# Grouped-query cross-attention on eight cores: ScalarE places half of the high key parts, the second queries are copied earlier, the first maxima use a score bank, round 0 starts three rows earlier

## The chip, the cores and the metric

One Trainium2 chip, one program on eight NeuronCores without communication. Each core computes 512 query rows of one batch element (two cores to an element). The metric is the device time in microseconds of one execution, that of the slowest core. Engines: TensorE (PE, matrix products), VectorE (DVE), ScalarE (ACT), GpSimd (POOL), and SyncE (SP), which issues nearly all transfers.

## The reference

```python
q = hidden_state @ Wq + bq
k = encoder_hidden_state @ Wk + bk
v = encoder_hidden_state @ Wv + bv
q = q.reshape(b, l, KVH, GROUPS, HD).transpose(0, 2, 3, 1, 4)
k = k.reshape(b, s, KVH, HD).transpose(0, 2, 1, 3)
v = v.reshape(b, s, KVH, HD).transpose(0, 2, 1, 3)
scores = jnp.einsum('bkgld,bksd->bkgls', q, k) * scale
scores = scores + encoder_attention_mask[:, :, None, :, :]
attn = jax.nn.softmax(scores, axis=-1)
out = jnp.einsum('bkgls,bksd->bkgld', attn, v)
out = out.transpose(0, 3, 1, 2, 4).reshape(b, l, H)
x = out @ Wo + bo + hidden_state
mu, var = x.mean(-1), x.var(-1)
return (x - mu) * jax.lax.rsqrt(var + EPS) * gamma + beta
```

Four batch elements, 1024 positions, width 1024, 8 key groups of 4 heads of dimension 32, everything in fp32. The mask is zero in the given data.

## The kernel before

**Numbers in two parts.** Products run on operands of reduced precision, so each fp32 operand is split into a high part (a copy by ScalarE) and a low part (the difference, by VectorE), and a product is the sum of high x high, high x low and low x high. For scores the three terms are one product: q_stack holds 96 partitions (q high, q high, q low) for each head, k_stack 96 (k high, k low, k high) for each key group. The projections leave q_out_hi, q_out_lo, k_out_hi and k_out_lo in tiles of 128 partitions (four heads, or four groups, of 32), so the stacks are filled by copies from SBUF to SBUF, 32 partitions each: three for each of the 8 groups of keys (stack_k, L287 to L293) and 12 for each group of queries (stack_q, L295 to L303). SP issues them in one queue. k_out_hi is 128 x 2 x 1024: groups 0 to 3 are in its first half, 4 to 7 in its second.

**Stages.** 1. Keys and the first queries are projected while inputs come in. 2. The second queries are projected, then the values (L429 to L440): eight tiles of 128 positions, 24 products each. Between them TensorE puts rows of query scores (score_q, L398): a row is one head and 128 queries against all 1024 keys, two products into one of two score banks, sc_q[0] and sc_q[1] in turn; VectorE takes its maximum (maximum, L803) in one instruction. A group of queries has 16 rows. In this stage the rows are given by V_ROWS: none in tiles 0 and 1, three in each of tiles 2 to 7, that is 16 of the first group and 2 of the second. 3. turn_max (L415) transposes the 16 maxima of a group, ScalarE (read_max, L647) and VectorE (low_max, L822) write their negative in two parts to neg_max_t, and SP stores it as two further partitions of q_stack (store_max, L305), so that key scores come with the maximum subtracted. 4. The third group of queries is projected in quarters of 6 products (q_terms, L359). Two quarters stand ahead of round 0, with rows of scores after each by Q2_ROWS. 5. Eight rounds x of eight steps s (L515 to L549): four key scores (score_k, L453), their exponentials (ScalarE), the products with the values of the step before (times_v), a quarter of a later query projection in some steps, and rows of query scores of the next group, by ROWS_AT. LEAD is how many rows of the next group are done when a round begins: 7. POOL and VectorE add exponentials for the sums. 6. The output projection and the normalization.

**What orders the passage.** The order on each engine is the order of the code, all waits are semaphores. score_q's first row of a group waits for its 12 copies and the group's keys, every row for the maximum of the row before last in the same bank. In the first group the maxima are turned in misc, half of the bank pair out_misc, which the third query projection uses too, so q_terms(2, 0) waits for max_ready (L366). In the later groups they are turned in sc_q[1], and the second row of the next group waits for it (L408). Two tiles overlap in memory with others: the second wq_hi buffer lies on k_out_hi, so ScalarE's split_wq(2) (L587) waits for all copies of keys (L593), and VectorE takes the low part at its place behind value tile 5 (L898); one of the maximum's scrap tiles lies on k_out_lo, so VectorE's row 13 waits for copies (L814). SP's order from the first keys on:

```python
stack_k(0); load_wq(2); stack_k(1); load_mask(3)
sp.wait_ge(wv_lo_done, 1); sp.wait_ge(k_out2, 4)
stack_k(2); stack_k(3); stack_q(1); load_wq(3); store_max(0)
```

A sum of the mask's absolute values decides by a flag whether the rounds add the mask; ScalarE sums eight pieces (sum_mask, L630), TensorE (L448) and VectorE (L902) make one number of them.

## Time and profile before

| what | us |
|---|---|
| median of 3 runs | 387.27 (386.67 to 389.91) |
| the profiled execution, its own time | 388.15 |
| its span, slowest core (6) | 386.4 |
| spans of the other cores | 380.3 to 384.3 |
| TensorE busy, core 6 | 360.9 (93%) |
| VectorE / ScalarE / POOL busy | 297.0 / 196.4 / 224.2 |

The profile shows one execution, on the core that took longest unless another is named. A row of a timeline has the start from the span's beginning, the time, the engine, the line of the kernel, the instruction, its output and inputs, how many were merged, and in brackets how long the engine was idle ahead of it and what ended that. Matrix products overlap, so their times are longer than their distances. PEclk is the granted clock of TensorE as a share of full speed (2.4 GHz).

### The profile page before, as it was taken

How to read it: one execution, taken by the hardware profiler on the slowest of the kernel's cores; microseconds unless marked ns; L12 is line 12 of the kernel's file. 1: busy time of each engine (PE TensorE's matmuls, PEld its weight loads, DVE VectorE, ACT ScalarE, POOL GpSimd, SP SyncE). 2: the span in 40 equal slices, each digit the busy share in tenths (PEclk: the TensorE clock that was granted, in tenths of full speed). 3: DMA queues.
4: the chain of work that ended last, by engine and by line, in shares of the span. 5: the costliest groups of instructions: out<-in, count | busy, mean ns of one | idle time of the engine just before them, and what ended most of it. 6: DMA issues, size and time to landing. Idle time of an engine off the chain costs nothing.

```text
span 386.4 us, 5135 instructions; the slowest of 8 cores (380.3 to 386.4 us)
## 1 busy us (share of the span) xinstructions
PE 360.9 (93%) x1826; PEld 221.5 (57%) x1826; DVE 297.0 (77%) x432; ACT 196.4 (51%) x356; POOL 224.2 (58%) x93
## 2 busy tenths in 40 slices
PE   2999999878989999999999999999899999999992
PEld 2868999655546546544654653654444343478881
DVE  2685589754867996998899799797797547994974
ACT  4666421103665665666666556556575796521000
POOL 0000700000599799799799979979968949960000
PEclk9999999869999999999999999999899999999997
DMA  6999698400130040032013003002495230000121
GB/s 191 281 296 313 191 233 199 117 3 2 35 104 0 4 134 2 3 75 64 1 37 102 0 6 79 2 2 68 113 293 209 71 150 0 2 0 2 55 109 54
DMA packets 16173, 34.78 MB, mean 90 GB/s; under 512 B 3472, under 2 KB 5008, under 8 KB 15888
## 3 DMA queue, kind: packets, MB, share of 16 engines
q1 hardware_dynamic: 16144, 34.42, 30.5%
q8 instruction: 14, 0.23, 0.3%
q14 instruction: 15, 0.12, 0.1%
HBM read 22.75 MB, written 2.10 MB: 64 GB/s over the span
## 4 chain that ended last, share of the span: by engine, by line
PE 58%; SPq 15%; DVE 15%; issue 6%; DMA 4%; ACT 1%; DVEq 0%
PE sc_k L464 12%; PE sc_q L411 12%; PE out_misc L475 11%; PE out_misc L374 8%; SPq L303 8%; DVE junk L818 5%; SPq L293 4%; PE sc_q L555 3%; DMA x_raw<-xT 3%; PE out_misc L555 3%; PE sc_k L555 3%; PE sc_q L389 2%; DMA q_stack<-q_out_lo 2%; DVE wo_hi L868 1%; PE out_misc L488 1%
## 5 line engine op out<-in xcount | busy, mean ns | idle before, releaser
L742 POOL TENSOR_TENSOR probs<-probs 128x1024 f32<-128x1024 f32 x84 | 204.8, 2458 | 79.5 <-PE out_misc L475 63.1
L818 DVE CUSTOM_DVE_ANT_0 junk<-sc_q,mask_q 128x1024 bf16<-128x1024 f32 x122 | 145.3, 1219 | 40.8 <-PE sc_q L411 38.0
L669 ACT ACTIVATE probs<-sc_k 128x512 f32<-128x512 f32 x236 | 128.4, 597 | 85.9 <-PE sc_k L464 85.5
L411 PE MATMUL sc_q<-k_stack,q_stack 96*128 96x512 f32 x256 | 79.7, 413 | 6.7 <-DMA q_stack<-q_out_lo 2.9
L464 PE MATMUL sc_k<-q_stack,k_stack 98*128 98x512 f32 x236 | 84.7, 435 | 1.0 <-ACT probs L669 1.0
L464 PEld LDWEIGHTS sc_k<-q_stack,k_stack 98*128 98x128 f32 x236 | 40.1, 190 | 61.7 <-ACT probs L669 54.9
L475 PE MATMUL out_misc<-probs,v_sb 128*32 128x512 f32 x512 | 68.8, 609 | 0.1
L411 PEld LDWEIGHTS sc_q<-k_stack,q_stack 96*128 96x128 f32 x256 | 47.3, 196 | 22.9 <-DVE row_max L818 7.3
L735 POOL MEMSET k_stack<- 2x8192 f32 x1 | 6.9, 6933 | 40.4 <-DVE wv_lo L796 40.4
L859 DVE TENSOR_TENSOR probs<-probs 128x1024 f32<-128x1024 f32 x14 | 25.0, 1822 | 5.0 <-PE out_misc L475 5.0
L475 PEld LDWEIGHTS out_misc<-probs,v_sb 128*32 128x32 f32 x512 | 10.1, 108 | 20.2 <-issue 19.7
L374 PE MATMUL out_misc<-x_hi,wq_hi 128*128 128x512 f32 x48 | 19.5, 405 | 1.8 <-DVE neg_max_t L825 1.8
L389 PE MATMUL sc_q<-ctx_hi,wk_hi 128*128 128x512 f32 x32 | 13.5, 421 | 7.3 <-ACT ctx_hi L620 7.3
L374 PE MATMUL out_misc<-x_lo,wq_hi 128*128 128x512 f32 x48 | 19.4, 405 | 0.0
L374 PE MATMUL out_misc<-x_hi,wq_lo 128*128 128x512 f32 x48 | 19.4, 404 | 0.0
L768 DVE TENSOR_TENSOR wq_lo<-wq_raw,wq_hi 128x1024 fp32r<-128x1024 f32 x8 | 16.6, 2072 | 2.1 <-ACT wq_hi L596 2.0
L596 ACT ACTIVATE wq_hi<-wq_raw 128x1024 fp32r<-128x1024 f32 x8 | 8.5, 1060 | 17.6 <-DMA k_stack<-k_out_hi 15.6
L729 ACT ACTIVATE std<-mv,eps 128x1 f32<-128x1 f32 x4 | 1.2, 296 | 31.2 <-DVE mv L968 31.2
L790 DVE TENSOR_TENSOR ctx_lo<-ctx_raw,ctx_hi 128x512 fp32r<-128x512 f32 x16 | 10.8, 691 | 6.5 <-ACT ctx_hi L620 6.5
L555 PE MATMUL sc_q<-over_probs,k_stack 128*128 128x512 f32 x60 | 14.1, 392 | 0.3 <-DVE over_probs L875 0.3
L620 ACT ACTIVATE ctx_hi<-ctx_raw 128x512 fp32r<-128x512 f32 x16 | 10.1, 632 | 7.3 <-DMA ctx_raw<-ctxT 6.9
L389 PE MATMUL sc_q<-ctx_hi,wk_lo 128*128 128x512 f32 x32 | 13.2, 412 | 0.0
(113 smaller groups left out, 469.8 us busy)
## 6 DMA issues: line engine op xcount, KB each, us to landing
ctx_raw<-ctxT SPq DMA_DIRECT2D x16, 256.0 KB, 9.0
wq_raw<-wq SPq DMA_DIRECT2D x8, 512.0 KB, 3.7
q_stack<-q_out_hi SPq DMA_DIRECT2D x64, 64.0 KB, 2.0
wo_raw<-wo SPq DMA_DIRECT2D x8, 512.0 KB, 9.5
x_raw<-xT SPq DMA_DIRECT2D x4, 512.0 KB, 10.0
mask_q<-mask SPq DMA_DIRECT2D x4, 512.0 KB, 12.1
q_stack<-q_out_lo SPq DMA_DIRECT2D x32, 64.0 KB, 2.0
k_stack<-k_out_hi SPq DMA_DIRECT2D x16, 128.0 KB, 3.4
```

What stands on the lines that cost most here:

```text
L303: sp.dma_start(f32(q_stack[m % 3][row * D:(row + 1) * D, h]), f32(part[h * D:(h + 1) * D])).then_inc(q_loaded[m % 3], 16)
L374: last = nc.tensor.matmul(q_bank(m), (wq_hi, wq_lo)[w][wq_slot(m)][:, k], a[:, k], start=n == 0, stop=n == len(terms) - 1)
L389: nc.tensor.matmul(bank[2 * m + f], w[:, k, m * P:(m + 1) * P], ctx_hi[:, k, keys], start=k == 0 and n == 0, stop=False)
L411: last = nc.tensor.matmul(sc_q[r % 2][:, f * CH:(f + 1) * CH], q_stack[x % 3][0:R3, h, t * P:(t + 1) * P], k_stack[0:R3, x, f * CH:(f + 1) ...
L464: nc.tensor.matmul(k_bank(x, s, h), k_stack[0:R, x, s * P:(s + 1) * P], q_stack[x % 3][0:R, h], start=True, stop=True).then_inc(k_scored, 1)
L475: last = nc.tensor.matmul(out_ps[h * D:(h + 1) * D], v_sb[:, s, x * D:(x + 1) * D], probs[:, s, h], start=s == 0, stop=s == ST - 1, tile_p ...
L555: last = nc.tensor.matmul(tiles[t][:, cols], o_split[:, g, a, rows], (wo_first, wo_second)[w][g][:, cols], start=g == 0 and i == 0, stop=g ...
L669: nc.scalar.activation(probs[:, s, h], k_bank(x, s, h), ACT.Exp).then_inc(exp_done, 1)
L742: nc.gpsimd.tensor_tensor(flat(to)[:, cols], flat(tile)[:, cols], flat(to)[:, cols], ALU.add).then_inc(key_added, 1)
L768: nc.vector.tensor_tensor(wq_lo[wq_slot(m)][:], wq_raw[:], f32(wq_hi[wq_slot(m)][:]), ALU.subtract).then_inc(wq_lo_done, 1)
L818: nc.vector.tensor_tensor_reduce(out=(early_junk if early and r % 2 else junk[r % 2])[:], in0=sc_q[r % 2][:], in1=mask_q[:, t], scale=1.0, ...
L859: nc.vector.tensor_tensor(flat(ST - 1)[:, cols], flat(ST - 2)[:, cols], flat(ST - 1)[:, cols], ALU.add).then_inc(pair_added, 1)
```

## The change

In the text "second queries" are the queries of group 1, "rows" are rows of query scores.

1. Copies into k_stack. The high parts of groups 4 to 7 (8 copies) are no longer transfers; ScalarE writes them with eight activations of 32 x 1024, between its part of the second queries and its second mask sum. The low parts of groups 1 and 5, 2 and 6, 3 and 7 are one transfer each. Semaphores are set up anew for it: groups 0 to 3 wait for two high copies of their own, 4 to 7 for k_placed, each for its low copy. split_wq(2) waits for the eight high transfers and the eight activations; VectorE's row 13 waits for the low copies of sets 0 to 3.
2. SP's order. The copies of the second queries come behind those of key groups 0 and 1; the rest of the key copies come behind them.
3. The first maxima are turned in sc_q[1], like all others. The second row of the second queries waits for max_ready, the third query projection does not. The product of the mask's sums stands eight value products into the last value tile; VectorE does low_max(0) and the reduction ahead of the last value tile's addition.
4. Q2_ROWS has one row after each quarter in place of 3 and 2, LEADS is 4 for round 0, and round 0 has 19 rows: three in step 0, two in step 4 instead of one in each.

```diff
-ROWS_AT = [(1, 3, 2, 2, 1, 2, 2, 3)] * 5 + [(1, 3, 2, 2, 1, 3, 2, 2), (1, 2, 2, 2, 2, 0, 0, 0), (0,) * 8]
-LEAD = 7
+ROWS_AT = [(3, 3, 2, 2, 2, 2, 2, 3)] + [(1, 3, 2, 2, 1, 2, 2, 3)] * 4 + [(1, 3, 2, 2, 1, 3, 2, 2), (1, 2, 2, 2, 2, 0, 0, 0), (0,) * 8]
+LEADS = [4] + [7] * (NX - 1)
...
-Q2_ROWS = (3, 2)
+Q2_ROWS = (1, 1)
...
-        k_loaded = sems("k_loaded", 4)
+        k_hi_loaded, k_lo_loaded, k_placed = sems("k_hi_loaded", 4), sems("k_lo_loaded", 5), sem("k_placed")
...
-        K_SETS = ((0, 1), (1, 4), (4, 6), (6, 8))
-        K_SET_OF = [i for i, (a, b) in enumerate(K_SETS) for _ in range(a, b)]
+        K_LO_SETS = ((0,), (1, 5), (2, 6), (3, 7), (4,))
+        K_LO_SET_OF = {g: i for i, groups in enumerate(K_LO_SETS) for g in groups}
...
-            def stack_k(i):
-
-                first, end = K_SETS[i]
-                for g in range(first, end):
-                    at = g * D % P
-                    for row, part in enumerate((k_out_hi, k_out_lo, k_out_hi)):
-                        sp.dma_start(f32(k_stack[row * D:(row + 1) * D, g]), f32(part[at:at + D, g * D // P])).then_inc(k_loaded[i], 16)
+            def stack_k_hi(g):
+
+                at = g * D % P
+                for row in (0, 2):
+                    sp.dma_start(f32(k_stack[row * D:(row + 1) * D, g]), f32(k_out_hi[at:at + D, 0])).then_inc(k_hi_loaded[g], 16)
+
+            def stack_k_lo(i):
+
+                first, halves = K_LO_SETS[i][0], len(K_LO_SETS[i])
+                at, m = first * D % P, first * D // P
+                to = k_stack[D:2 * D, first:first + 4 * halves - 3:4]
+                sp.dma_start(f32(to), f32(k_out_lo[at:at + D, m:m + halves])).then_inc(k_lo_loaded[i], 16)
...
-            stack_k(0)
+            stack_k_hi(0)
+            stack_k_lo(0)
             load_wq(2)
-            stack_k(1)
-            load_mask(3)
             sp.wait_ge(wv_lo_done, 1)
             sp.wait_ge(k_out2, 4)
-            stack_k(2)
-            stack_k(3)
+            stack_k_hi(1)
+            stack_k_lo(1)
+            load_mask(3)
             stack_q(1)
+            for i in range(2, 4):
+                stack_k_hi(i)
+            for i in range(2, 5):
+                stack_k_lo(i)
             load_wq(3)
...
                     pe.wait_ge(wq_lo_done, m + 1)
-                    if m == 2:
-                        pe.wait_ge(max_ready, 1)
-                    elif m > 2:
+                    if m > 2:
...
-                elif r == 1 and x > 1:
+                elif r == 1 and x > 0:
                     pe.wait_ge(max_ready, x)
...
-                nc.tensor.transpose(max_bank(x)[0:MAX_WIDE, 0:P], row_max[:, start:start + MAX_WIDE], ident[:]).then_inc(max_turned, 1)
+                nc.tensor.transpose(sc_q[1][0:MAX_WIDE, 0:P], row_max[:, start:start + MAX_WIDE], ident[:]).then_inc(max_turned, 1)
...
+                    if t == ST - 1 and n == CT - 1:
+                        pe.wait_ge(v_added, 6)
+                        pe.wait_ge(ones_set, 1)
+                        pe.wait_ge(mask_summed, NC * TT)
+                        nc.tensor.matmul(out_ps[0:D, 0:TT * NC], ones[:], mask_abs[:], start=True, stop=True).then_inc(mask_met, 1)
                     if t == ST - 1 and n == 2 * CT - 1:
-                        pe.wait_ge(v_added, 6)
                         pe.wait_ge(consts_set, 2)
                         pe.wait_ge(consts_in, 48)
                         turn_max(0)
-                        pe.wait_ge(ones_set, 1)
-                        pe.wait_ge(mask_summed, NC * TT)
-                        nc.tensor.matmul(out_ps[0:D, 0:TT * NC], ones[:], mask_abs[:], start=True, stop=True).then_inc(mask_met, 1)
...
                 elif m == 2:
-                    for i, (first, end) in enumerate(K_SETS):
-                        act.wait_ge(k_loaded[i], 48 * (end - first))
+                    for loaded in k_hi_loaded:
+                        act.wait_ge(loaded, 32)
+                    act.wait_ge(k_placed, 8)
...
             q_out(1)
+            act.wait_ge(k_out1, 4)
+            act.wait_ge(wv_lo_done, 1)
+            for g in range(4, NX):
+                at = g * D % P
+                for row in (0, 2):
+                    nc.scalar.activation(k_stack[row * D:(row + 1) * D, g], f32(k_out_hi[at:at + D, 1]), ACT.Copy).then_inc(k_placed, 1)
...
                 if (x, r) == (0, EARLY_ROWS + 1):
-                    for i in range(2):
-                        dve.wait_ge(k_loaded[i], 48 * (K_SETS[i][1] - K_SETS[i][0]))
+                    for i in range(4):
+                        dve.wait_ge(k_lo_loaded[i], 16)
...
                 rows("v", t, 1)
+                if t == ST - 1:
+                    low_max(0)
+                    dve.wait_ge(mask_met, 1)
+                    nc.vector.tensor_reduce(mask_sum[:], out_ps[0:D, 0:TT * NC], AX.X, ALU.add).then_inc(flag_step, 1)
                 dve.wait_ge(v_projected, t + 1)
```

SP's queue between the first group's keys and the next wq, before (names: q_stack_61 is the stack of the second queries; 32x1024 is the size of a copy):

```order
L293 DMA k_stack<-k_out_hi 32x1024
L313 DMA mask_q<-mask 128x1024
L293 DMA k_stack<-k_out_hi 32x1024 [waits k_out2,wv_lo_done]
L293 DMA k_stack<-k_out_lo 32x1024
L293 DMA k_stack<-k_out_hi 32x1024 x2
...
L293 DMA k_stack<-k_out_hi 32x1024
L303 DMA q_stack_61<-q_out_hi 32x512 [waits q_out2]
L303 DMA q_stack_61<-q_out_hi 32x512 x7
L303 DMA q_stack_61<-q_out_lo 32x512 x4
L265 DMA wq_raw<-wq 128x1024 [waits wq_lo_done]
```

The same place on SP after the change:

```order
L261 DMA wq_raw<-wq 128x1024 [waits wq_lo_done]
L287 DMA k_stack<-k_out_hi 32x1024 [waits k_out2,wv_lo_done]
L287 DMA k_stack<-k_out_hi 32x1024
L294 DMA k_stack<-k_out_lo 32x2x1024
L314 DMA mask_q<-mask 128x1024
L304 DMA q_stack_61<-q_out_hi 32x512 [waits q_out2]
L304 DMA q_stack_61<-q_out_hi 32x512 x7
L304 DMA q_stack_61<-q_out_lo 32x512 x4
L287 DMA k_stack<-k_out_hi 32x1024 x4
L294 DMA k_stack<-k_out_lo 32x2x1024 x2
L294 DMA k_stack<-k_out_lo 32x1024
```

The 12 copies of the second queries had all 24 key copies ahead of them and have six now; seven key copies moved behind them.

TensorE from the row ahead of the turned maxima to the third query projection, before (ident is the identity of the transpose, wv_lo the values' weights, wq_hi_83 those of the third queries):

```order
L411 MATMUL sc_q<-k_stack,q_stack_61 128x512 [waits q_maxed,k_loaded1,q_loaded1]
L411 MATMUL sc_q<-k_stack,q_stack_61 128x512
L419 MATMUL out_misc<-ident,row_max 80x128 [waits consts_in,q_maxed,consts_set,v_added]
L448 MATMUL out_misc<-mask_abs,ones 32x8 [waits mask_summed]
L436 MATMUL sc_k<-wv_lo,ctx_hi 128x256
...
L411 MATMUL sc_q<-k_stack,q_stack_61 128x512 [waits q_maxed]
L411 MATMUL sc_q<-k_stack,q_stack_61 128x512
L374 MATMUL out_misc<-x_hi,wq_hi_83 128x512 [waits max_ready,wq_lo_done]
```

The same place on TensorE after the change:

```order
L418 MATMUL sc_q<-k_stack,q_stack_61 128x512 [waits k_hi_loaded1,q_maxed,k_lo_loaded1,q_loaded1]
L418 MATMUL sc_q<-k_stack,q_stack_61 128x512
L426 MATMUL sc_q<-ident,row_max 80x128 [waits q_maxed,consts_in,consts_set]
L443 MATMUL sc_k<-wv_lo,ctx_hi 128x256
...
L418 MATMUL sc_q<-k_stack,q_stack_61 128x512 [waits q_maxed,max_ready]
L418 MATMUL sc_q<-k_stack,q_stack_61 128x512
L377 MATMUL out_misc<-x_hi,wq_hi_83 128x512 [waits wq_lo_done]
```

The wait for max_ready moved from the projection to the row of scores ahead of it; the product of the mask's sums left this place for one eleven products earlier.

## Rows read from the trace of the kernel before

**Rows 1.** Table of cores: span and mean granted clock

```profile
core 5: 381.7 us, clock 0.990
core 6: 386.4 us, clock 0.977
```

**Rows 2.** Stretches of core 6, columns as in the first row

```profile
core 6: us, PE busy (x) PEld busy (x) DVE busy (x) ACT busy (x) POOL busy (x), PEclk, DMA share, GB/s
52.00:56.00 4.00, 4.00 (x30) 3.73 (x29) 3.83 (x6) 0.00 (x0) 0.00 (x0) 1.00 0.99 228
70.00:80.00 10.00, 7.19 (x35) 5.63 (x35) 6.23 (x11) 1.32 (x2) 0.00 (x0) 0.83 0.33 92
80.00:90.00 10.00, 8.67 (x24) 6.26 (x24) 4.96 (x12) 0.00 (x0) 0.00 (x0) 0.66 0.01 3
```

**Rows 3.** Core 6, TensorE in order of time: start, us, instruction

```profile
66.83 0.63 PE L411 MATMUL sc_q<-k_stack,q_stack 96*128 96x512 f32 x2
...
68.25 0.63 PE L411 MATMUL sc_q<-k_stack,q_stack 96*128 96x512 f32 x2
...
71.54 0.63 PE L411 MATMUL sc_q<-k_stack,q_stack 96*128 96x512 f32 x2
...
74.88 1.05 PE L411 MATMUL sc_q<-k_stack,q_stack 96*128 96x512 f32 x2 [1.76 <-DMA q_stack<-q_out_lo]
...
80.71 0.47 PE L374 MATMUL out_misc<-x_hi,wq_hi 128*128 128x512 f32 x1 [1.76 <-DVE neg_max_t L825]
...
89.55 0.63 PE L464 MATMUL sc_k<-q_stack,k_stack 98*128 98x512 f32 x2
```

**Rows 4.** Core 6, SP's queue in order of time: start, us

```profile
48.41 0.51 SPq L293 DMA_DIRECT2D k_stack<-k_out_hi  x1
...
64.67 6.22 SPq L303 DMA_DIRECT2D q_stack<-q_out_hi  x8
70.92 2.49 SPq L303 DMA_DIRECT2D q_stack<-q_out_lo  x4
```

**Rows 5.** Chain that ended last, core 6: start, us, what

```profile
72.83 2.01 DMA q_stack<-q_out_lo
...
80.37 0.20 DVE neg_max_t L825
...
96.39 0.47 PE sc_q L411 x2
96.87 1.38 PE out_misc L374 x6
```

**Rows 6.** Core 5, TensorE in order of time

```profile
68.56 0.63 PE L411 MATMUL sc_q<-k_stack,q_stack 96*128 96x512 f32 x2
...
73.88 0.63 PE L411 MATMUL sc_q<-k_stack,q_stack 96*128 96x512 f32 x2
...
78.61 0.47 PE L374 MATMUL out_misc<-x_hi,wq_hi 128*128 128x512 f32 x1 [1.76 <-DVE neg_max_t L825]
...
85.06 0.63 PE L464 MATMUL sc_k<-q_stack,k_stack 98*128 98x512 f32 x2
```

**Rows 7.** ScalarE, core 6: a group by form, then an instruction of the timeline

```profile
L624 ACT ACTIVATE wv_hi<-wv_raw 128x2048 fp32r<-128x2048 f32 x1 | 1.9, 1918 | 1.4 <-DMA wv_raw<-wv 1.4
...
66.48 1.06 ACT L596 ACTIVATE wq_hi<-wq_raw 128x1024 fp32r<-128x1024 f32 x1 [15.56 <-DMA k_stack<-k_out_hi]
```

**Rows 8.** Core 6, VectorE in order of time

```profile
67.58 1.23 DVE L768 TENSOR_TENSOR wq_lo<-wq_raw,wq_hi 128x1024 fp32r<-128x1024 f32 x1
...
72.48 1.22 DVE L818 CUSTOM_DVE_ANT_0 junk<-sc_q,mask_q 128x1024 bf16<-128x1024 f32 x1
...
104.25 2.32 DVE L768 TENSOR_TENSOR wq_lo<-wq_raw,wq_hi 128x1024 fp32r<-128x1024 f32 x1
```

**Rows 9.** Waits, core 6, 48 to 145 us: in total, times, longest

```profile
PE sc_q L411 <- DMA q_stack<-q_out_lo: 2.7, 2, 1.8
...
PE sc_q L411 <- DVE row_max L818: 1.6, 4, 0.6
```

More of the change, by code:

```diff
@@ L91, in ahead @@
 def ahead(x, s):
-    at = [LEAD + sum(ROWS_AT[x][:s]) + r for r in range(ROWS_AT[x][s])]
+    at = [LEADS[x] + sum(ROWS_AT[x][:s]) + r for r in range(ROWS_AT[x][s])]
     return [(x + 1 + a // ROWS, a % ROWS) for a in at if x + 1 + a // ROWS < NX]
@@ L242, in wide @@
             return at == start if first else at >= start
-        def max_bank(x):
-            return misc if x == 0 else sc_q[1]
         def scaled(x):
@@ L402, in score_q @@
                     pe.wait_ge(q_loaded[x % 3], ring(x, 3, 192))
-                    first, end = K_SETS[K_SET_OF[x]]
-                    pe.wait_ge(k_loaded[K_SET_OF[x]], 48 * (end - first))
+                    i = K_LO_SET_OF[x]
+                    pe.wait_ge(k_lo_loaded[i], 16)
+                    if x < 4:
+                        pe.wait_ge(k_hi_loaded[x], 32)
+                    else:
+                        pe.wait_ge(k_placed, 2 * (x - 3))
                     if x == 0:
                         pe.wait_ge(k_out2, 4)
-                elif r == 1 and x > 1:
+                elif r == 1 and x > 0:
                     pe.wait_ge(max_ready, x)
@@ L650, in read_max @@
                     act.wait_ge(nm_loaded[(x - 2) % 3], ring(x - 2, 3, 32))
-                nc.scalar.activation(neg_max_t[max_rows(x), 0], max_bank(x)[max_rows(x), 0:P], ACT.Copy, scale=-1.0).then_inc(max_high, 1)
+                nc.scalar.activation(neg_max_t[max_rows(x), 0], sc_q[1][max_rows(x), 0:P], ACT.Copy, scale=-1.0).then_inc(max_high, 1)
             def load_mask(n):
@@ L824, in low_max @@
                 dve.wait_ge(max_high, x + 1)
-                nc.vector.scalar_tensor_tensor(neg_max_t[max_rows(x), 1], max_bank(x)[max_rows(x), 0:P], -1.0,
+                nc.vector.scalar_tensor_tensor(neg_max_t[max_rows(x), 1], sc_q[1][max_rows(x), 0:P], -1.0,
                                                f32(neg_max_t[max_rows(x), 0]), ALU.mult, ALU.subtract).then_inc(max_ready, 1)
@@ L898, in _ @@
                     split_wq(2)
-            low_max(0)
-            dve.wait_ge(mask_met, 1)
-            nc.vector.tensor_reduce(mask_sum[:], out_ps[0:D, 0:TT * NC], AX.X, ALU.add).then_inc(flag_step, 1)
             dve.wait_ge(flag_step, 1)
```

## Prediction

> **What bounds the kernel now.** I read five views, in this order. First the table of cores: the reported time is that of the slowest, core 6 with a span of 386.4 us, while core 5 ends at 381.7 [rows 1]. Before any stall is priced, one has to ask which cores share it. Next the stretches of core 6: TensorE is busy 7.19 and 8.67 of 10 us between 70 and 90 us, and there its granted clock is 0.83 and 0.66, where 1.00 stands at 52 to 56; that is, part of the stretch runs at 1.2 instead of 2.4 GHz [rows 2]. This is the passage from the value projection to round 0. Later TensorE is hardly ever idle, so what is saved here is kept to the end.
>
> Third, TensorE's own instructions there [rows 3]. Up to 68.25 a row of query scores and eight value products come every 1.42 us (66.83 to 68.25). The first row of the second queries could follow the row of 71.54 by the same 1.42, at 72.96. It starts at 74.88; the q_stack copy ends the idle time of 1.76 us. At 80.71 there is another 1.76 us, until neg_max_t is there. The first key scores of round 0 come at 89.55. Fourth, SP's queue [rows 4]: from 48.41 it issues 21 copies into k_stack and one mask load, and only at 64.67 the 12 copies of the second queries, until 73.41; the last takes 2.01 us to land [rows 5]. Fifth, core 5 [rows 6]: it has the same passage at full clock, from its second queries at 73.88 to its key scores at 85.06, 11.18 us against 14.67 on core 6. So about 3.5 us of core 6's lag is clock.
>
> The slowest profiled core has 386.4, the execution reports 388.15: 1.75 us lie around the span. The median shown, 387.27, is 0.9 below that execution; I sum against the execution and leave the 0.9 in the range.
>
> **SP's part.** Copies into k_stack fall from 24 to 13: eight of high parts go to ScalarE, and eight of low parts become five (groups 1 to 3 go with 5 to 7, two in a copy; 0 and 4 go alone). Ahead of the second queries SP now has 2 + 1 copies and the mask load, then the 12. The 22 issues from 48.41 to 64.67 took 0.74 us each [rows 4], so 16 take 11.8: issued by 60.2, landed by 62.3, where they are wanted at 72.96. That wait is gone with 10 us to spare, and what is late next is the first maxima, below.
>
> Behind them SP has four more high copies (by 20 x 0.74 = 14.8, at 63.2) and then the low ones of groups 2, 6, 3 and 7 (by 64.7). Two things hang on these. ScalarE's third wq split writes over k_out_hi and waits for the last high copy: today it starts at 66.48 after 15.56 us of idle time [rows 7]; that is 1.8 after the last key copy was issued; by that it can start at 65.0. VectorE takes its difference at 67.58 [rows 8] and is in time if ScalarE starts by 66.4. On core 6 nothing changes by it, on cores where it came later a little is won. VectorE's maximum of row 13 now waits for the low copies of groups 3 and 7, 64.7 + 2.0 = 66.7, before 70.0, when it is wanted (67.58 plus 1.23 for the difference and 1.22 for row 12). I take both as hidden; uncovered, each microsecond late costs one, since VectorE and through two score banks TensorE stand behind it.
>
> The rule that speaks against this part is in the Trainium skill, "Trainium Kernel Development and Optimization", Key Constraints: transfers of all queues share the same 16 DMA engines, so that another queue saves issue time alone. The row bears it out as far as it goes: the engines are 0.99 busy at 52 to 56 us, moving 228 GB/s [rows 2]. By bytes the transfers up to the second queries are 2.3 MB (wq, mask, 0.5 of keys, 0.8 of queries), 10.1 us at 228 GB/s, against 11.8 by issues; either way they are in time.
>
> **ScalarE's copies.** Eight of 32 x 1024. The trace has no such form. A copy of 128 x 1024 takes 1.06 us, one of 128 x 2048 1.92 [rows 7]. My bounds are a quarter of the first, 0.27, if time went by elements, and the second, 1.92; I take 1.06, the row with the same length in each partition. That is 8.5 us, and the mask sums behind it move by as much, in an idle time of 15.56 us that begins at 50.9: ScalarE is free again at 59.4, and it costs nothing. At 1.92 it would be 66.3, just in time.
>
> **The first maxima.** They are turned in sc_q[1] now, not in misc. So the third query product no longer waits for max_ready, and the second row of the second queries does. VectorE's order also changes: low_max comes ahead of the last value tile. In core 6's time: the maximum of row 15 ends at 73.71 [rows 8], the turn follows about 0.15 later (0.4 after TensorE has done row 0: an idle bit that is partly there on other cores today). VectorE has the maximum of the new row until 74.92 (1.22), then low_max, and 0.34 from its start TensorE goes on (80.37 to 80.71) [rows 3, 5]: 75.26. Its eight value products were done at 74.8, so 0.45 us is lost in place of 1.76. After that come row, product, row, product, row, with 0.47 for a row of scores and 1.38 for a quarter of six query products [rows 5]: 3 x 0.47 + 2 x 1.38 = 4.2, key scores at 79.45. The stored maxima, with two issues of 0.62 [rows 4] and a landing of 2.01, are in q_stack at 78.5, in time by 1 us. Saved: 89.55 - 79.45 = 10.1.
>
> **Three rows into round 0.** The two quarters now carry one row each instead of 3 and 2, so round 0 has 19 rows instead of 16. TensorE pays them there: 3 x 0.47 = 1.4. VectorE's 3 x 1.22 = 3.7 must fit. TensorE's waits today, from 48 to 145 us, are 1.6 us for maxima and 2.7 for query copies, of which 1.76 is the one above, so 0.9 is in round 0 [rows 9]. Walking both engines through the new order I find row 14 of the second queries waiting some 0.7 (VectorE first has the 2.32 us difference of wq [rows 8]) and the turn of the second maxima some 0.6; against 0.9 for the third queries' copies and about half of the 1.6 for maxima today. I take zero net, with -1 and +2 as bounds (below the +3.7 that it would be with none of it hidden).
>
> **Sum.** Core 6: 386.4 - 10.1 + 1.4 = 377.7. Core 5 by the same steps: from its row 13 at 68.56 [rows 6] the same 11.2 us (68.25 to 79.45) give 79.76 instead of 85.06, so 381.7 - 5.3 + 1.4 = 377.8. The other six, by the same steps, come out at or under these two. Core 5's and core 6's tails from the first key scores are 296.6 and 296.85. Slowest core 377.8, plus 1.75: **379.5 us**. The gain reported, 8.7 us, is that of core 6; core 5 gains only 4.
>
> **Rivals.** *The low clock stays.* For it: two or three short waits remain in the same place (0.4 and 0.4 us, and a small one for row 14), and core 6 fell to 1.2 GHz after such a place. Against: core 5 had 1.76 us of idle time at 78.61 [rows 6] and shows no fall. Price: the 3.5 us of core 6: 383.0. By the Trainium skill, "TensorE: Matmul & The Clock Gate", Part 1, the low level is the default and activity lifts it, so any remaining gap counts against the clock; the row of core 5 at 78.61 shows a gap that did not.
>
> *VectorE sets round 0.* For it: it gets 3.7 us more in a round where it already makes TensorE wait [rows 9]. Against: TensorE's own 1.4 is in the sum, and VectorE has no pair sums and no norms to do in this first round. Price: all 3.7: 383.2.
>
> *The copies of ScalarE hold the split (slower).* Place: split of wq behind the eight copies, VectorE in order behind it, TensorE at row 14. It bites from 1.92 us a copy, ends level with before at 1.92 + 7.8 / 8 = 2.9, and at 3.4 us a copy the time is 391.3. For it: no row shows a copy that shifts partitions; against it: three times the row of that length.
>
> *The change does not do what it says*, because maxima, not query copies, held the cores: core 5 had no copy wait at all. Then only the second wait of 1.76, less the new 0.4, goes: on core 5 381.7 - 1.4 = 380.3, and with 1.75 a time of 382.0.
>
> **Chances.** The forecast 0.68 with its own range 377.5 to 381.3; low clock 0.12; VectorE 0.10; only the maxima 0.07; copies 0.03. About 1% (3.9 us) is what a measurement of this kernel can tell from no change, so faster is below 383.4. The first and the fourth are below it, of the second and third, at 383.0 and 383.2, two thirds: 0.68 + 0.07 + 0.15 = 0.90, which I lower to 0.87, since two rivals can come together; 0.10 same; 0.03 slower. The range is 376.8 to 383.3: below, a round 0 that gives back its -1 and the 0.9 of the median; above, the two rivals at 383 and a little.
>
> **What would show it.** Right: second queries' copies issued by about 60 us; no idle time for a q_stack copy at the first of their rows; a wait of 0.3 to 0.6 us for neg_max_t ahead of the second; granted clock 1.00 from 70 to 90 us; first key scores 79 to 80 us; eight ScalarE copies of about 1.06 us; spans of all cores within 3 us. Wrong: clock below 0.9 in 70:90 (first rival), over 3 us of TensorE's idle time between 80 and 110 us (second), a split of wq after 68 us (third), key scores later than 82 us.

## The result and the profile after

The changed kernel takes 383.08 us (median; 382.16 to 385.05) against 387.27: a ratio of 0.9895, interval 0.9854 to 0.9936. That is 4.2 us or 1.1% faster, inside the range, 3.6 us above the forecast of 379.5 and 0.2 below the range's upper end of 383.3. Of the forecast gain of 8.7 us about half came. A further execution of 423.09 us, in which the four cores of one die had a mean clock of 0.81 to 0.87, is left out of the comparison. The profiled execution has 382.19 us. The table of cores of the changed kernel, whose lines answer to [rows 1]:

```profile
core 0: 380.4 us, clock 0.984
core 1: 377.2 us, clock 0.997
core 2: 377.2 us, clock 0.997
core 3: 380.2 us, clock 0.985
```

The slowest core is now core 0 with 380.4, where 377.8 was forecast. Cores 1 and 2 reach 377.2. So there are two groups again, as before, and they differ in clock. Core 6, the slowest before, went from 386.4 to 378.7; core 0, the slowest now, only from 381.9 to 380.4. TensorE on core 0 in order of time, the places that answer to [rows 3] (start, us, instruction, in brackets the idle time before it and what ended it):

```profile
71.61 0.63 PE L418 MATMUL sc_q<-k_stack,q_stack 96*128 96x512 f32 x2
...
73.39 0.63 PE L418 MATMUL sc_q<-k_stack,q_stack 96*128 96x512 f32 x2
73.95 0.28 PE L426 MATMUL sc_q<-ident,row_max 128*80 128x128 f32 x1
...
75.69 0.73 PE L418 MATMUL sc_q<-k_stack,q_stack 96*128 96x512 f32 x2 [0.52 <-DVE neg_max_t L840]
...
79.95 0.63 PE L472 MATMUL sc_k<-q_stack,k_stack 98*128 98x512 f32 x2
...
82.82 0.63 PE L418 MATMUL sc_q<-k_stack,q_stack 96*128 96x512 f32 x2
85.77 1.22 PE L418 MATMUL sc_q<-k_stack,q_stack 96*128 96x512 f32 x2 [2.32 <-DVE row_max L833]
86.79 1.05 PE L472 MATMUL sc_k<-q_stack,k_stack 98*128 98x512 f32 x2
```

Both waits of 1.76 us of [rows 3] are gone: the first row of the second queries follows without idle time for a copy, and ahead of the second stand 0.52 us. The first key scores are issued at 79.95. But the third row of step 0 of round 0 waits 2.32 us for a maximum, a wait that the prediction does not have. Behind it the same matmuls take 1.22 and 1.05 us instead of 0.63: the clock. The stretches of core 0, then those of core 1, answering to [rows 2] (columns as there):

```profile
70.00:80.00 10.00, 9.46 (x53) 7.61 (x53) 8.15 (x19) 1.22 (x2) 0.00 (x0) 1.00 0.15 51
80.00:90.00 10.00, 7.68 (x28) 4.05 (x27) 4.84 (x8) 3.26 (x6) 0.00 (x0) 0.76 0.01 2
70.00:90.00 20.00, 17.14 (x79) 11.66 (x79) 12.99 (x27) 4.47 (x8) 0.00 (x0) 0.88 0.08 27
```

```profile
80.00:90.00 10.00, 7.79 (x37) 5.05 (x36) 5.51 (x9) 4.34 (x8) 0.00 (x0) 1.00 0.01 2
```

From 70 to 80 us TensorE is busy 9.46 of 10 us (before 7.19, core 6). From 80 to 90 the granted clock is 0.76 on core 0, 0.83 to 0.90 on cores 3, 4, 5 and 6, and 1.00 on cores 1, 2 and 7, though the wait stands on all eight, with 2.00 to 2.53 us. Cores 3 and 4 lose 1.4 us more later, where their clock is 0.83 from 270 to 280 us; cores 3, 5 and 6 of the kernel before show the same 0.83 in the same stretch. On core 1, with the clock at 2.4 GHz throughout, it reads:

```profile
85.70 0.74 PE L418 MATMUL sc_q<-k_stack,q_stack 96*128 96x512 f32 x2 [2.21 <-DVE row_max L833]
86.28 0.63 PE L472 MATMUL sc_k<-q_stack,k_stack 98*128 98x512 f32 x2
```

What VectorE does at that time on core 0, where TensorE waits for its maximum:

```profile
80.30 1.23 DVE L833 CUSTOM_DVE_ANT_0 junk<-sc_q,mask_q 128x1024 bf16<-128x1024 f32 x1 [0.63 <-PE sc_q L418]
81.45 0.08 DVE L833 DVE_READ_ACCUMULATOR2_ANT row_max<- 128x1 f32 x1
84.49 1.22 DVE L833 CUSTOM_DVE_ANT_0 junk<-sc_q,mask_q 128x1024 bf16<-128x1024 f32 x1 [2.95 <-issue]
85.64 0.08 DVE L833 DVE_READ_ACCUMULATOR2_ANT row_max<- 128x1 f32 x1
```

The row that it takes at 84.49 was issued on TensorE at 80.42. VectorE was free from 81.53 and waited for nothing that the profile shows: "issue". (On cores 1, 2, 5 and 7 the same gap, 2.72 to 2.79 us, is put down to TensorE's row, which was done there too: a label can hide such a gap.) The chain of waits has the same place in finer steps (start, us, what):

```profile
80.97 0.21 DVEq L956
...
81.28 0.07 DVEq L957
...
81.54 2.80 issue
84.34 0.02 DVEq L79
```

L956 of the changed kernel is the load of the mask flag into a register, L957 the branch on it: VectorE's program for rounds 0 to 7 stands twice, once with the mask's addition and once, behind Else, without. The mask is zero, so Else is run. Its first instruction comes 2.80 us behind the branch. The same pause stands in the kernel before, on core 6:

```profile
91.72 0.08 DVE L818 DVE_READ_ACCUMULATOR2_ANT row_max<- 128x1 f32 x1
93.99 1.23 DVE L818 CUSTOM_DVE_ANT_0 junk<-sc_q,mask_q 128x1024 bf16<-128x1024 f32 x1 [2.18 <-issue]
```

There TensorE had two quarters behind it in which five rows were scored, step 0 asked for one row more, and nobody waited for the pause.

### The profile page after: what moved, and what is told of

It reads as the page before. It is cut to its first block, busy times and chain, and to the rows that moved or that the text cites. A ratio compares the mean times of both kernels' runs of the same rounds, so it can differ in the third digit from the quotient of the medians.

```text
span 380.4 us, 5142 instructions; the slowest of 8 cores (377.2 to 380.4 us)
## 1 busy us (share of the span) xinstructions
PE 356.9 (94%) x1826; PEld 219.2 (58%) x1826; DVE 295.7 (78%) x432; ACT 204.8 (54%) x364; POOL 225.3 (59%) x93
## 4 chain that ended last, share of the span: by engine, by line
PE 67%; DVE 15%; issue 6%; SPq 6%; DMA 4%; ACT 1%; DVEq 0%
PE sc_q L418 13%; PE sc_k L472 12%; PE out_misc L483 11%; PE out_misc L377 8%; DVE junk L833 5%; SPq L304 4%; PE out_misc L443 3%; PE sc_q L563 3%; DMA x_raw<-xT 3%; PE out_misc L563 3%; PE sc_k L563 3%; PE sc_k L443 3%; PE sc_k L377 2%; PE sc_q L392 2%; DVE wo_hi L883 1%
## 5 line engine op out<-in xcount | busy, mean ns | idle before, releaser
L418 PE MATMUL sc_q<-k_stack,q_stack 96*128 96x512 f32 x256 | 77.7, 404 | 6.7 <-DVE row_max L833 4.0
L418 PEld LDWEIGHTS sc_q<-k_stack,q_stack 96*128 96x128 f32 x256 | 46.2, 191 | 21.1 <-DVE row_max L833 7.5
L874 DVE TENSOR_TENSOR probs<-probs 128x1024 f32<-128x1024 f32 x14 | 24.2, 1762 | 5.0 <-PE out_misc L483 5.0
L563 PEld LDWEIGHTS sc_q<-over_probs,k_stack 128*128 128x128 f32 x60 | 11.2, 188 | 3.1 <-DVE over_probs L890 0.8
```

What stands on the lines that cost most here:

```text
L418: last = nc.tensor.matmul(sc_q[r % 2][:, f * CH:(f + 1) * CH], q_stack[x % 3][0:R3, h, t * P:(t + 1) * P], k_stack[0:R3, x, f * CH:(f + 1) ...
L563: last = nc.tensor.matmul(tiles[t][:, cols], o_split[:, g, a, rows], (wo_first, wo_second)[w][g][:, cols], start=g == 0 and i == 0, stop=g ...
L874: nc.vector.tensor_tensor(flat(ST - 1)[:, cols], flat(ST - 2)[:, cols], flat(ST - 1)[:, cols], ALU.add).then_inc(pair_added, 1)
```

## The experiments

To compare the cores of different kernels I use three times of a core: A, the turn of the first maxima (73.95 above); K, the first key scores; B, the turn of the second maxima, late in round 0. A itself lies anywhere between 73.7 and 76.9 us in kernels with the same work ahead of it (the fifth experiment, whose copies hold A, apart). One reason is the clock far ahead of it: in the profiled executions of all eight experiments the granted clock is 0.81 to 0.98 from 10 to 40 us on every core, in those of the kernel before and of the changed kernel 1.00. So A is left out of the comparison, and absolute times of these executions are up to some 2 us later for a reason that is not the edit. Before: K - A 10.3 to 14.0, B - A 30.8 to 34.5, end - A 305.7 to 310.7 (median of the cores 307.8). After: K - A 6.0 on every core, B - A 29.3 or 29.4 on the three cores with a full clock (1, 2, 7; called the clean cores), 30.9 to 31.2 on cores 3 to 6 and 32.3 on core 0; end - A 303.1 to 306.4 (median 304.8).

The theory is that VectorE's branch pauses it on entering round 0, that the three rows in step 0 made TensorE wait for that, and that the low clock follows the wait. The rivals are that three rows in a step are too many for VectorE anyway, and that the clock falls whatever the wait.

The first four ran beside the kernel before at 388.38 us, the last four at 388.02. Ratios are to these.

**One row in step 0, three in steps 2 and 3.** The branch stays, fewer rows follow it:

```diff
-ROWS_AT = [(3, 3, 2, 2, 2, 2, 2, 3)] + ...
+ROWS_AT = [(1, 3, 3, 3, 2, 2, 2, 3)] + ...
```

> Round 0's 19 rows are spread (1, 3, 3, 3, 2, 2, 2, 3) over its steps instead of (3, 3, 2, 2, 2, 2, 2, 3); all else as changed. Theory (VectorE stands still for some 3 us when it enters the rounds behind the flag, and three rows in step 0 make TensorE wait for it): the wait of 2.3 us ahead of the third row of step 0 is gone, the granted clock from 80 to 90 us is back at 1.00, the second maxima are turned at about 102 us instead of 106.3, and the time is 378 to 380 us. Rival (the three more rows in round 0 are simply too much for VectorE, wherever they stand): the wait only moves into steps 1 to 4, the turn is at 105 us or later, the time within 1 us of the changed kernel's 383. Second rival (the low clock comes from the short waits ahead of the rounds, at 75 us): the clock stays below 0.9 from 80 to 90 us.

Measured: 382.58 us, ratio 0.9871 (0.9833 to 0.9909); the granted clock from 70 to 130 us is 1.00 on all eight cores; B - A 29.6 or 29.7 on each, end - A 303.1 to 304.6 (median 303.2). The waits of TensorE on core 0:

```profile
85.97 0.99 PE L472 MATMUL sc_k<-q_stack,k_stack 98*128 98x512 f32 x2 [0.33 <-ACT probs L684]
...
95.47 0.73 PE L418 MATMUL sc_q<-k_stack,q_stack 96*128 96x512 f32 x2 [1.02 <-DVE row_max L833]
...
100.25 0.73 PE L418 MATMUL sc_q<-k_stack,q_stack 96*128 96x512 f32 x2 [1.03 <-DVE row_max L833]
...
106.17 0.31 PE L426 MATMUL sc_q<-ident,row_max 128*80 128x128 f32 x1 [0.64 <-DVE row_max L833]
```

The time is above the 378 to 380 that the theory gave, the turn lies at 106.17 instead of 102, and a wait stands in steps 2 and 3: the marks of the rival. Those of the clock are the theory's. The pause is still there, 2.72 to 3.07 us on every core, and hidden. The fall of the clock is gone, and so are the two groups of cores. But B - A is no shorter than on a clean core of the changed kernel: the one wait of 2.2 us has come back as two of 1.02 and one of 0.64, since the rows must still go somewhere and three in a step with no query product between them are issued faster than VectorE's 1.15 us each. So the move takes away the clock's part and not the wait's. The two intervals, of this kernel and of the changed one, overlap, so the times do not show that this kernel is faster than the changed one; the cores of the one profiled execution of each have a median of end - A that is 1.6 us shorter here.

**VectorE without its branch.** Only the unmasked program is kept, so for a mask that is not zero the addition of the mask on VectorE is missing. The load of the flag, the branch and the masked copy of the program go together:

```diff
-            has_mask = dve.value_load(flag[0:1, 0:1], min_val=0, max_val=1)
-            with dve.If(has_mask != 0):
-                rounds(True)
-            with dve.Else():
-                rounds(False)
+            rounds(False)
```

> The changed kernel with VectorE's branch on the mask flag left out (it always runs the rounds without mask addition, which is what the given mask leads to; the case of a mask that is not zero is left out on VectorE). Theory: the 2.95 us in which VectorE stands idle between the fourth and fifth maximum of the second queries shrink below 0.5 us, TensorE's wait of 2.3 us in step 0 goes, the clock stays at 1.00, time 376 to 379 us. Rival (VectorE is simply loaded with rows): the idle time was never the limit, VectorE is busy without a gap and TensorE still waits over 1.5 us in step 0; time within 1 us of 383.

Measured: 380.42 us, ratio 0.9825 (0.9787 to 0.9864), 1.4 us above the expected range. VectorE at the place of the pause, core 0:

```profile
81.91 1.23 DVE L833 CUSTOM_DVE_ANT_0 junk<-sc_q,mask_q 128x1024 bf16<-128x1024 f32 x1 [0.63 <-PE sc_q L418]
83.06 0.08 DVE L833 DVE_READ_ACCUMULATOR2_ANT row_max<- 128x1 f32 x1
83.06 1.22 DVE L833 CUSTOM_DVE_ANT_0 junk<-sc_q,mask_q 128x1024 bf16<-128x1024 f32 x1
84.21 0.08 DVE L833 DVE_READ_ACCUMULATOR2_ANT row_max<- 128x1 f32 x1
```

The fifth maximum begins where the fourth ends, and TensorE's three rows of step 0 go without a wait. B - A is 26.9 on all eight cores, against 29.3 or 29.4 on the clean cores with the branch: 2.4 to 2.5 us, about the wait, which is 2.00 to 2.26 on those. The clock is 1.00 on all eight from 70 to 130. The stretches of core 0 show it:

```profile
80.00:90.00 10.00, 10.00 (x48) 7.15 (x47) 7.22 (x12) 4.85 (x9) 0.00 (x0) 1.00 0.01 2
```

Entering the rounds by the branch is the cause of pause and wait. With three rows in step 0 and the same waits elsewhere (0.28 and 0.41 us later in the round, as in the changed kernel), the rival of too many rows falls for this order of the rows; for that of the first experiment its waits of 1.02 us are real.

**The rows of before** (part 4 undone, parts 1 to 3 kept):

```diff
-ROWS_AT = [(3, 3, 2, 2, 2, 2, 2, 3)] + ...
-LEADS = [4] + [7] * (NX - 1)
+ROWS_AT = [(1, 3, 2, 2, 1, 2, 2, 3)] + ...
+LEADS = [7] + [7] * (NX - 1)
...
-Q2_ROWS = (1, 1)
+Q2_ROWS = (3, 2)
```

> Part 4 undone alone: 3 and 2 rows ahead of round 0, lead 7, round 0 with 16 rows (1, 3, 2, 2, 1, 2, 2, 3). Theory: the pause of VectorE falls behind a single row again and costs TensorE 0.5 us instead of 2.3; ahead of the round the rows wait for maxima (0.6 to 1 us each twice), first key scores at 83 to 84 us instead of 80; no fall of the clock; time 380 to 382 us, so part 4 as written gave nothing or lost up to 2 us. Rival (beginning round 0 three rows sooner is a gain of its own): slower than the changed kernel by 1.5 us or more, 384.5 or above.

Measured: 383.71 us, ratio 0.9894 (0.9861 to 0.9927), the same as the changed kernel's; the theory had 380 to 382, the rival 384.5 or more, so neither has the time. K - A is 8.7 instead of 6.0, B - A 29.2, end - A 304.0 to 305.6 (median 304.3), the clock 1.00 everywhere in the passage. The pause is 2.06 to 2.27 us, hidden. So parts 1 to 3 alone give all of the measured gain. What they give on a core that had neither a copy wait nor a low clock is read on core 5, before and here (its other rows of before are in [rows 6]):

```profile
74.80 0.28 PE L419 MATMUL out_misc<-ident,row_max 128*80 128x128 f32 x1 [0.29 <-DVE row_max L818]
```

```profile
74.32 0.28 PE L426 MATMUL sc_q<-ident,row_max 128*80 128x128 f32 x1
76.06 0.73 PE L418 MATMUL sc_q<-k_stack,q_stack 96*128 96x512 f32 x2 [0.52 <-DVE neg_max_t L840]
...
83.02 0.64 PE L472 MATMUL sc_k<-q_stack,k_stack 98*128 98x512 f32 x2
```

K - A falls from 10.3 to 8.7 there, as on cores 0 and 2: 1.6 us, of which 1.24 are the wait for the first maxima (1.76 to 0.52). That is part 3; the copies of part 1 have no share in it. Moving the rows brings the key scores 2.7 us forward, and at B nothing of it is left: 29.2 against 29.3 or 29.4 on clean cores, and 30.9 to 32.3 on the five others. On the clean cores end - A is 1.2 us shorter than with the old rows (303.1 and 303.2 against the median of 304.3), most of it behind B: there the old rows wait 0.2 to 1.0 us for the copies of the third queries, as the kernel before does, and the new ones not at all. That is part of it; the rest I did not find.

**SP's order undone.** ScalarE's copies are kept, the second queries go behind all key copies again:

```diff
             load_mask(3)
-            stack_q(1)
             for i in range(2, 4):
                 stack_k_hi(i)
             for i in range(2, 5):
                 stack_k_lo(i)
+            stack_q(1)
```

> Only SP's order undone: the copies of the second queries behind all 13 key transfers, ScalarE's eight copies kept. Theory (the fewer transfers alone remove the wait): the 12 copies are issued by 48.4 + 23 x 0.7 = 64.5 us and land by 66.5, ahead of 73.4 when they are wanted; no wait for a q_stack copy, time within 1 us of the changed kernel's 383. Rival (the order is what did it, as the prediction's sum for the order has it): TensorE waits for q_stack at the first row of the second queries, and the time rises by the wait.

Measured: 384.01 us, ratio 0.9905 (0.9871 to 0.994). SP's queue on core 0, start and us:

```profile
54.00 4.34 SPq L287 DMA_DIRECT2D k_stack<-k_out_hi  x4
58.38 2.34 SPq L294 DMA_DIRECT2D k_stack<-k_out_lo  x3
60.77 5.87 SPq L304 DMA_DIRECT2D q_stack<-q_out_hi  x8
66.68 2.49 SPq L304 DMA_DIRECT2D q_stack<-q_out_lo  x4
```

The last copy is issued by 69.2 us, the second queries are wanted at about 76, and no core waits for them. K - A is 6.0, and end - A has a median of 304.9, as in the changed kernel. With thirteen copies instead of 24 the order is worth nothing that can be measured.

**The high parts by SP again.** The order is kept, ScalarE's eight copies are transfers once more, behind the second queries:

```diff
-            for i in range(2, 4):
+            for i in range(2, 8):
                 stack_k_hi(i)
...
-                    act.wait_ge(k_placed, 8)
...
-            for g in range(4, NX):
-                at = g * D % P
-                for row in (0, 2):
-                    nc.scalar.activation(k_stack[row * D:(row + 1) * D, g], f32(k_out_hi[at:at + D, 1]), ACT.Copy).then_inc(k_placed, 1)
```

> ScalarE's eight copies undone: SP issues all 16 high copies, those of groups 2 to 7 behind the second queries; the rest as changed. Theory (the copies by ScalarE are what lets the second queries go first without delaying the wq split): the last high copy is issued by 48.4 + 28 x 0.7 = 68 us, the split of wq on ScalarE starts at about 70 instead of 64.3, VectorE waits 3 us ahead of it and TensorE as long at the third row of tile 6 or the next; no wait for q_stack; time 2.5 to 3.5 us over the changed kernel, 385.5 to 386.5. Rival (SP's order alone is enough, ScalarE's share is superfluous): within 1 us of the changed kernel.

Measured: 392.29 us, ratio 1.0091 (1.0073 to 1.011), slower than before. ScalarE's split of wq on core 6, and what TensorE had to wait for:

```profile
75.13 1.06 ACT L601 ACTIVATE wq_hi<-wq_raw 128x1024 fp32r<-128x1024 f32 x1 [21.42 <-DMA k_stack<-k_out_hi]
```

```profile
78.64 1.22 PE L415 MATMUL sc_q<-k_stack,q_stack 96*128 96x512 f32 x2 [5.72 <-DVE row_max L823]
```

SP issues the last of twelve high copies by 71.4 us, the split starts at 75.13, VectorE's difference stands behind it and a row of scores behind that: 5.72 us on core 6, 1.5 to 3.4 on the others. The expectation had 3 us and 385.5 to 386.5; the clock falls on top, to 0.66 or 0.83 from 90 to 100 us on seven cores and in the stretches ahead of it on core 6. So the new order without ScalarE's copies is harmful, and with the new order they are needed. This is the chain that the prediction named for the slower rival, with the late transfer in the place of slow copies.

**Two ways to hide the pause and ease the steps.** The first takes the rows of the first experiment and VectorE's difference of wq in step 5 of round 0 instead of step 2:

```diff
-                        if s == WQ_LO_AT and x + Q_FIRST < NX:
+                        if s == (5 if x == 0 else WQ_LO_AT) and x + Q_FIRST < NX:
```

> As e1_rows_1333, and VectorE takes the low part of wq (2.3 us) in step 5 of round 0 instead of step 2, behind the turn of the second maxima. Theory (between the first and the second turn TensorE waits because three rows come in a heap while VectorE has the pause, the q_out difference and this split): the waits of 1.02 us at the third rows of steps 2 and 3 shrink to under 0.5 together with the 0.64 at the turn; from turn to turn 27.5 us instead of 29.6; time 379.5 to 381.5. Rival (the heaps of three alone set the waits): the distance from turn to turn stays above 29 us, time as e1_rows_1333.

Measured: 388.42 us, ratio 1.0008 (0.9993 to 1.0022). The waits of 1.02, 1.02 and 0.64 us stayed as they were, so the difference was not what caused them, and a new one came ahead of a query product, on core 0:

```profile
112.82 0.50 PE L377 MATMUL out_misc<-x_hi,wq_hi 128*128 128x512 f32 x1 [2.78 <-DVE wq_lo L783]
```

It was about 2.8 us on five cores and 0.58 on three; end - A is 309.9 to 310.3 on the five and 304.0 to 306.2 on the three. Between the two groups, 4 to 6 us apart, the wait explains 2.2; the granted clock of the five is 0.94 to 0.97 from 70 to 130 us, of the three 1.00.

The second has two rows and one in the quarters and a three-row step less, with the same late difference:

```diff
-ROWS_AT = [(3, 3, 2, 2, 2, 2, 2, 3)] + ...
-LEADS = [4] + [7] * (NX - 1)
+ROWS_AT = [(1, 3, 2, 3, 2, 2, 2, 3)] + ...
+LEADS = [5] + [7] * (NX - 1)
...
-Q2_ROWS = (1, 1)
+Q2_ROWS = (2, 1)
```

> Rows (2, 1) ahead of round 0, lead 5, 18 rows in round 0 as (1, 3, 2, 3, 2, 2, 2, 3), and the late split of e6. Theory (the pause of VectorE costs TensorE little if only one row stands in step 0, and heaps cost less if there are fewer): no wait over 0.6 us from 80 to 105 us but one of 0.5 to 0.8 ahead of round 0, turn to turn 27 us, time 379 to 381, below the changed kernel by 2 to 3 us. Rival (VectorE's sum of work is the bound, whatever the order): turn to turn 29 us or more.

Measured: 387.02 us, ratio 0.9962 (0.994 to 0.9983). One heap of three instead of two gives one wait of 1.02, and B - A is 28.5 on all cores, 0.8 better than a clean core of the changed kernel. The late difference took it back: 2.24 us ahead of the query product at 110.54 on core 0, 2.17 to 2.25 on all eight, and the clock falls on seven of them. Both were misses of mine: I had taken VectorE's difference for movable without asking when its result is wanted. These rows with the difference in step 2, which is what the first two results point to, were not tried.

**The branch earlier.** It is taken ahead of the last maximum of the value tiles, three maxima sooner; the flag is computed one maximum sooner, the rest of the order stays:

```diff
-                rows("v", t, 2)
+                if t < ST - 1:
+                    rows("v", t, 2)
...
-            for part in range(len(Q2_ROWS)):
-                rows("q", 2, part)
 
             def rounds(masked):
+                rows("v", ST - 1, 2)
+                for part in range(len(Q2_ROWS)):
+                    rows("q", 2, part)
```

> The changed kernel with VectorE's branch on the flag taken earlier: ahead of the maximum of the second row of the second queries (rows 1, 2 and 3 are in both branches now). Theory (the pause of 2.8 us belongs to entering the branch, wherever that is, and part of it now lies where VectorE waited for TensorE anyway, 0.57 + 0.55 + 0.63 us): a pause of 2.5 to 3 us with nothing but the flag ahead of it at 76 us, TensorE's wait of 2.3 us in step 0 gone, waits of 0.5 to 1.5 us at rows 3 and 4 instead; turn to turn 28 us; time 380 to 382. Rival (the pause is a wait for something else in the rounds, data or an engine): it stays at 81 us, between the fourth and the fifth maximum.

Measured: 383.2 us, ratio 0.9867 (0.9851 to 0.9884), above the expected 380 to 382. VectorE on core 0:

```profile
77.59 0.13 DVE L920 TENSOR_SCALAR flag<-mask_sum 32x1 int32<-32x1 f32 x1
81.68 1.23 DVE L833 CUSTOM_DVE_ANT_0 junk<-sc_q,mask_q 128x1024 bf16<-128x1024 f32 x1 [3.96 <-issue]
```

TensorE on core 0:

```profile
82.97 0.73 PE L418 MATMUL sc_q<-k_stack,q_stack 96*128 96x512 f32 x2 [1.68 <-DVE row_max L833]
```

The pause moved with the branch, 3.91 to 4.12 us on the eight cores (the flag's load stands open in it too; from the branch to the first instruction behind it the chain of core 0 shows 2.80 us, as in the changed kernel), and the wait with it: 1.64 to 1.84 us ahead of the second row of the quarters, none in step 0. K - A is 7.9 to 8.2, B - A 29.0 to 30.6; five cores show a clock below 1.00 from 80 to 90 and end - A has a median of 304.7, where the changed kernel has 304.8. So this too confirms the cause and gains nothing that I can tell from the changed kernel.

## Why the prediction was right and where it was wrong

**The passage to the first key scores** held in its order, with small errors of size. On core 0, SP's queue, answering to [rows 4]:

```profile
50.88 6.13 SPq L304 DMA_DIRECT2D q_stack<-q_out_hi  x8
57.07 2.48 SPq L304 DMA_DIRECT2D q_stack<-q_out_lo  x4
59.58 2.80 SPq L287 DMA_DIRECT2D k_stack<-k_out_hi  x4
62.43 1.92 SPq L294 DMA_DIRECT2D k_stack<-k_out_lo  x3
```

The second queries are issued by 59.6 (forecast 60.2), the low copies by 64.4 (64.7). ScalarE's copies and split, answering to [rows 7]:

```profile
48.08 8.62 ACT L656 ACTIVATE k_stack<-k_out_hi 32x1024 fp32r<-32x1024 f32 x8
...
64.28 1.06 ACT L605 ACTIVATE wq_hi<-wq_raw 128x1024 fp32r<-128x1024 f32 x1 [4.50 <-DMA k_stack<-k_out_hi]
```

The eight take 8.62 us, 1.08 each (forecast 1.06): a quarter of the partitions does not shorten them, nor does the shift lengthen them. The split starts at 64.28 (65.0). The wait for the maxima is 0.52 (0.45). The key scores come at 79.91 on core 6 (79.45) and at 80.77 on core 5 (79.76), at 79.76 to 80.84 on all. From row 13 to them both cores take 11.47 us instead of 11.2, and core 5 was 0.74 later at row 13 than before. Across the kernels, parts 1 to 3 of the change give the gain (third experiment). With the new order ScalarE's copies are needed (fifth), and with these copies the order is not (fourth); part 3 with all copies and the order of before was not run. The prediction had both causes in one term and did not tell them apart.

**Round 0** is where it failed, in the step "I take zero net, with -1 and +2 as bounds". The prediction walked VectorE through the new order by its busy times and took 0.7 us for row 14. It overlooked the 2.18 us marked "issue" on core 6 of before, since no engine waited for them there; with three rows in step 0 they are uncovered. That is the missing term: a wait of 2.0 to 2.5 us on every core. On the clean cores 1, 2 and 7 the stretch from K to B grew by 2.80, 2.83 and 2.75 us, where 1.4 and net zero were forecast: the zero should have been about +1.4, inside its bound. It did not show in the sum, since behind B 1.7, 1.1 and 1.0 us were won that I had not looked for there (the wait for the third queries' copies, 0.33, 0.62 and 0.63 us on these cores of before, stands there; I had counted it within the round). So from K to the end these cores grew by 1.1, 1.7 and 1.7 us against 1.4: on the clean cores the total came out by two errors that cancel, which is luck.

**The clock** is the rest, and the first rival. The forecast had 1.00 from 70 to 90 us; core 0 has 0.88, below the 0.9 that was named as the rival's mark, and the spans of the cores lie 3.2 us apart instead of within 3. I gave it 0.12, with a price of 3.5 us at the old place. It came in round 0, behind the new wait. Price on core 0: B - A of 32.3 against 29.3, 3.0 us, and 1.6 to 1.9 on cores 3 to 6. From K to the end core 0 has 300.4, where 296.85 + 1.4 = 298.25 was forecast for core 6: 2.2 us; with 0.5 at K it ends 2.7 above core 6's 377.7, 2.6 above the slowest core's 377.8. The time around the span was 1.79 (1.75), and the median lies 0.9 above the profiled execution, as it lay 0.9 below it before: 2.6 + 0.9 gives the 3.5, and the 0.04 around the span the 3.6. Argument and place of my case against the rival were both weak: "core 5 had 1.76 us of idle time at 78.61 ... and shows no fall" was one core of eight, and in the same execution five cores of before show a clock below 1.00 in 70 to 90. A rival that five of eight cores have already shown deserves more than 0.12.

By the Trainium skill, "Runtime: NRT & Kernel Launch", Instruction fetch mechanics, a taken branch to instructions that are not in the window already fetched makes the engine stall until a DMA has brought them. The traces agree as far as they show it: the pause of 2.80 us goes when the branch does, and in the stretch of 79 to 86 us of core 0 four packets pass the instruction queue (packets, MB, share), two of them inside the pause, where two pass with the branch left out:

```profile
q14 instruction: 4, 0.03, 1.6%
```

From 65 to 107 us it is four in the kernel before as well, and two without the branch. That the fetch is all of the pause is not shown by it.

**The other rivals.** VectorE as the bound of round 0 was priced at 3.7 us with none of it hidden; its mark, over 3 us of TensorE's idle time between 80 and 110, is just met on core 0 (2.32 + 0.29 + 0.41 = 3.02) and on cores 3, 4 and 6 (up to 3.2), and missed on the other four (core 1: 2.21 + 0.29 + 0.41 = 2.91). The branch accounts for the largest part, and without it 0.69 is left, so it is not VectorE's work that binds. Slow copies of ScalarE did not come. That only the maxima count has with 382.0 the number nearest to the measured one, and the runs bear out its mechanism further than its chance of 0.07 allowed: on cores 0, 2 and 5, with a full clock and no copy wait before, parts 1 to 3 gave 1.6 us from A to K against its 1.4. Another 2.7 us to K on every core come from the moved rows and are spent again by B. What it leaves out are the cores that the copies held: cores 3, 4 and 6 of before waited 0.78, 1.72 and 1.76 us for them, the other five not at all; no core of the changed kernel waits for them. How much of the 4.2 us is the copies' and how much the maxima's was not separated.

**Shown and not shown.** Shown: branch to pause, pause to wait, worth 2.4 to 2.5 us of B - A, by leaving it out and by moving it. Shown as going together, not as cause: the wait and the low clock. In 24 cores of the first three experiments no wait in the passage is over 1.03 us and no clock falls; with waits of 1.6 to 2.5 us it falls on some cores and not on others: five of eight in the changed kernel, six in the fourth experiment, all eight in the fifth, seven in the seventh (2.17 to 2.25 us), five in the last, and five before, where every core has the wait of 1.76. Cores 0, 2 and 5 of before, which stayed at 1.00, had 1.38, 1.23 and 0.80 us beside it, core 1, which fell, nothing longer than 0.71. In the sixth the five cores with 2.8 us fell and the three with 0.58 did not. What decides it on a core stays open. Undoing the bank of the first maxima alone was not tried, so parts 1 to 3 are not split further than by the fourth and fifth experiments.

## What to carry to other kernels

An idle time that nobody waits for is still a term as soon as the change takes away its cover: list the gaps on an engine that no other engine explains, those marked "issue" first, before giving it work earlier, and look for branches in its code there. Rows moved out of a busy stretch have to be paid where they land, in steps that issue them no faster than the engine behind can take them. And a helper that takes transfers off a queue can make the reordering of that queue unnecessary, so it is worth trying each half alone. The slowest core can also be another one after the change: ask what the change gives on a core that did not have the stall.

## What the runs showed of the hardware

- Entering a branch cost VectorE 2.7 to 3.1 us between two maxima (2.06 to 2.27 where it had its next instruction later anyway) and 3.9 to 4.1 with the flag's load inside; the compare itself shows as 0.07.
- ScalarE's copies of 32 x 1024, most of them from one group of partitions to another, take 1.08 us each, the split of 128 x 1024 1.06: between these two forms the number of partitions makes no difference.
- With single waits of TensorE of 2.0 to 2.5 us on all eight cores, the same program fell to 1.2 GHz on five cores and stayed at 2.4 on three; other orders with such waits fell on six, seven and eight cores. With about the same idle time cut into pieces of at most 1.03 us it fell on none.
